# A routed expert kernel: stores of y moved to ScalarE's queue, two wide loads of the adapter matrices, and the routing list one batch earlier

## What was changed

b_parts in DRAM holds rank before adapter, and b_st is loaded from it by two transfers with broadcast (64 and 32 partitions) where there were six of 16 partitions. The stores of y are issued by ScalarE behind its copies; the wait for the fills goes with them. SyncE's queue has the fills, expert loads and copies of x to `out` one after another. PE reads the adapter numbers shortly before their use, not eight at once. `base(2, 1)` comes after the logits, and the list is made in batch 5, not 6. The second half of the last tile's down product goes to a bank of ps_h and no longer waits for the tile before it.

```diff
--- before.py
+++ after.py
@@ -90,7 +90,7 @@
 
 def build(nc, xT, x, wT, w, a_all, b_rows, b_all, experts, consts, late_consts, zeros, out):
     y_rows = nc.dram_tensor("y_rows", (TOKENS, D), F32).ap()
-    b_parts = nc.dram_tensor("b_parts", (2, ADAPTERS, RANK, D), F32).ap()
+    b_parts = nc.dram_tensor("b_parts", (2, RANK, ADAPTERS, D), F32).ap()
 
     start = nc.sbuf_base + (-nc.sbuf_base) % 64
 
@@ -348,10 +348,6 @@
                 for i in range(PAIRS):
                     load_pair(e, i)
 
-            def store_y(tb):
-                sp.wait_ge(y_copied, tb + 1)
-                sp.dma_start(y_rows[tb * P:(tb + 1) * P, :], y_sb[:, tb % Y_SLOTS]).then_inc(y_stored[tb % Y_SLOTS], 16)
-
             def start_out(part):
                 rows = slice(part * 2 * P, (part + 1) * 2 * P)
                 sp.dma_start(out[rows, :], x[rows, :]).then_inc(out_is_x, 16)
@@ -382,52 +378,33 @@
             load_x(3)
             sp.wait_ge(b_lo_done, 1)
             for part in range(2):
-                sp.dma_start(b_parts[part].rearrange("a r n -> (a r) n"), b_hl[:, part].bitcast(F32)).then_inc(b_stored, 16)
+                sp.dma_start(b_parts[part].rearrange("r a n -> a r n"), b_hl[:, part].bitcast(F32)).then_inc(b_stored, 16)
             load_x(4)
             load_x(5)
             sp.wait_ge(b_stored, 32)
             sp.wait_ge(g8_done, 1)
             for part, rows in enumerate((slice(0, 2 * THIRD), slice(2 * THIRD, AROWS))):
-                for g in range(rows.start // RANK, rows.stop // RANK):
-                    sp.dma_start(b_st[g * RANK:(g + 1) * RANK].bitcast(F32), b_parts[part].rearrange("a r n -> r a n")).then_inc(b_in, 16)
+                n = (rows.stop - rows.start) // RANK
+                sp.dma_start(b_st[rows].bitcast(F32).rearrange("p a n -> p (a n)"),
+                             b_parts[part].rearrange("r a n -> r (a n)").unsqueeze(0).to_broadcast([n, RANK, ADAPTERS * D])).then_inc(b_in, 16)
             load_x(6)
             load_x(7)
+            fill(GROUP, 10)
             load_expert(0)
-            store_y(0)
-            store_y(1)
-            fill(GROUP, 10)
-            store_y(2)
-            store_y(3)
             fill(10, BLOCKS)
             load_expert(1)
-            sp.wait_ge(y_filled, 32)
-            store_y(4)
-            store_y(5)
             start_out(0)
+            start_out(1)
             load_expert(2)
+            for part in range(2, BLOCKS // 2):
+                start_out(part)
             group_stored(0)
-            store_y(6)
-            store_y(7)
-            start_out(1)
-            start_out(2)
-            start_out(3)
-            store_y(8)
-            store_y(9)
-            start_out(4)
-            start_out(5)
             group_stored(1)
-            store_y(10)
-            store_y(11)
-            start_out(6)
-            start_out(7)
             sp.wait_ge(list_done, 1)
             load_expert(3)
-            store_y(12)
-            store_y(13)
+            sp.wait_ge(y_done, 12)
             load_expert(4)
             group_stored(2)
-            store_y(14)
-            store_y(15)
             group_stored(3)
             sp.wait_ge(y_done, BLOCKS)
             sp.wait_ge(xa_done, BATCHES)
@@ -469,6 +446,12 @@
                 if tb >= Y_SLOTS:
                     act.wait_ge(y_stored[tb % Y_SLOTS], 16 * (tb // Y_SLOTS))
                 nc.scalar.copy(y_sb[:, tb % Y_SLOTS], ps_y[tb % Y_RING][:]).then_inc(y_copied, 1)
+
+            def store_y(tb):
+                act.wait_ge(y_copied, tb + 1)
+                if tb == GROUP:
+                    act.wait_ge(y_filled, 32)
+                act.dma_start(y_rows[tb * P:(tb + 1) * P, :], y_sb[:, tb % Y_SLOTS]).then_inc(y_stored[tb % Y_SLOTS], 16)
 
             split_x0(0)
             split_wt(0)
@@ -500,17 +483,23 @@
             scale_xa(3)
             copy_y(0)
             copy_y(1)
+            store_y(0)
+            store_y(1)
             split_x(6)
             scale_xa(4)
             split_x(7)
             scale_xa(5)
             copy_y(2)
             copy_y(3)
+            store_y(2)
+            store_y(3)
             scale_xa(6)
             scale_xa(7)
             split_pair(0)
             copy_y(4)
             copy_y(5)
+            store_y(4)
+            store_y(5)
             act.wait_ge(gap_done, 1)
             nc.scalar.activation(gap_exp[:], gap[:], ACT.Exp).then_inc(gap_exp_done, 1)
             split_pair(1)
@@ -520,6 +509,9 @@
                 if tb == 6:
 
                     nc.scalar.activation(silu_in[:], sconst[:, 0:1], ACT.Silu)
+                if tb % 2 == 1:
+                    store_y(tb - 1)
+                    store_y(tb)
                 if tb - 3 < EARLY_PAIRS:
                     split_pair(tb - 3)
 
@@ -534,7 +526,7 @@
 
                         nc.scalar.activation(scaled[:, par, 0:D // 2], ps_o[par][:, 0:D // 2], ACT.Copy, scale=w_tile[:, i])
                         act.wait_ge(t_down, t)
-                        nc.scalar.activation(scaled[:, par, D // 2:D], ps_o[1 - par][:, D // 2:D], ACT.Copy, scale=w_tile[:, i]).then_inc(t_scaled, 1)
+                        nc.scalar.activation(scaled[:, par, D // 2:D], ps_h[1 - par][:, D // 2:D], ACT.Copy, scale=w_tile[:, i]).then_inc(t_scaled, 1)
                     else:
                         nc.scalar.activation(scaled[:, par], ps_o[par][:], ACT.Copy, scale=w_tile[:, i]).then_inc(t_scaled, 1)
 
@@ -887,10 +879,11 @@
             def adapter_of(b):
                 return pe.value_load(adapter_b[0:1, b:b + 1], min_val=0, max_val=ADAPTERS - 1)
 
-            def delta(b, a):
+            def delta(b, a=None):
+                a = adapter_of(b) if a is None else a
                 pe.wait_ge(xa_lo_done, b + 1)
                 if b == 0:
-                    pe.wait_ge(b_in, 16 * 2 * GROUPS)
+                    pe.wait_ge(b_in, 32)
                 rows = b_st[:, bass.ds(a, 1)].rearrange("p a n -> p (a n)")
                 for j in range(2):
                     mm(ps_y[(2 * b + j) % Y_RING][:], xa_st[:, b, j * P:(j + 1) * P], rows, start=False, stop=True).then_inc(y_done, 1)
@@ -929,7 +922,6 @@
                 nc.tensor.transpose(ps_wg[:, c * EXPERTS:(c + 1) * EXPERTS], g8[:, c * P:(c + 1) * P], const(C_EYE, EXPERTS, EXPERTS))
             nc.tensor.transpose(ps_g, g8[:, D:], const(C_EYE, EXPERTS, EXPERTS)).then_inc(w_gate_done, 1)
             base(1, 0, (2, 3))
-            adapter = [adapter_of(b) for b in range(BATCHES)]
             pe.wait_ge(gate_copied, 1)
             for b in range(BATCHES):
                 final = mm(ps_gate[:, b * EXPERTS:(b + 1) * EXPERTS], select[:, b], g_all[:], start=True, stop=True)
@@ -942,39 +934,42 @@
             logits(0)
             first_product(3)
             logits(1)
-            delta(0, adapter[0])
+            delta(0)
             logits(2)
             first_product(4)
             base(1, 1)
             logits(3)
             first_product(5)
-            delta(1, adapter[1])
+            delta(1)
             logits(4)
             first_product(6)
             base(2, 0)
             logits(5)
             first_product(7)
-            base(2, 1)
             logits(6)
             logits(7)
-            delta(2, adapter[2])
+            base(2, 1)
+            delta(2)
             base(3, 0)
             pe.wait_ge(setup_done, 1)
             pe.wait_ge(chosen_done, 1)
             all_chosen = chosen[:].rearrange("p t e -> p (t e)")
             mm(ps_rank, upper[:], all_chosen, start=True, stop=True)
             mm(ps_count, ones[:], all_chosen, start=True, stop=True).then_inc(rank_done, 1)
+
+            late_adapter = [adapter_of(b) for b in (4, 5)]
             base(3, 1)
-            delta(3, adapter[3])
+            late_adapter += [adapter_of(b) for b in (6, 7)]
+            delta(3)
             for b in range(4, BATCHES):
                 base(b, 0)
-                if b == 6:
+                if b == 5:
                     pe.wait_ge(onehots_done, 1)
                     for i in range(ENTRIES):
                         final = mm(ps_list, r_eq[:, i // 2, :, i % 2], q_val[:, i // 2, :, :, i % 2].rearrange("p v t -> p (v t)"), start=(i == 0), stop=(i == ENTRIES - 1))
                     final.then_inc(list_done, 1)
                 base(b, 1)
-                delta(b, adapter[b])
+                delta(b, late_adapter[b - 4])
 
             def split(e):
                 pe.wait_ge(w_lo_done, PAIRS * (e + 1))
@@ -999,10 +994,8 @@
 
             def last_down(t, par, e):
                 for half in range(2):
-                    if half == 1:
-                        pe.wait_ge(t_scaled, t - 2)
                     for n in range(3 * KM):
-                        final = down_product(ps_o[par ^ half], par, e, n, slice(half * D // 2, (half + 1) * D // 2))
+                        final = down_product((ps_o[par], ps_h[1 - par])[half], par, e, n, slice(half * D // 2, (half + 1) * D // 2))
```

## The program it belongs to

```python
# x: (8, 256, 512), float32, 2048 tokens; 8 adapters of rank 16, 8 experts, top 2, M = 256
def cond(x, W, A, Bm, scalings, adapter_idx):          # y, the input of the experts
    H = einsum('btd,od->bto', x, W)
    xa = einsum('btd,brd->btr', x, A[adapter_idx])
    delta = einsum('btr,bor->bto', xa, Bm[adapter_idx])
    return H + delta * scalings[adapter_idx][:, None, None]

def ffn(y, w_gate, wi_0, wi_1, wo):
    logits = y @ w_gate
    top_logits, top_idx = top_k(logits, 2)
    weights = softmax(top_logits)
    # the rows of y sorted by expert, each expert:
    inter = silu(sorted_y @ wi_0[e]) * (sorted_y @ wi_1[e])
    out_sorted = inter @ wo[e]
    # unsorted, and the two rows of a token summed with its weights

out = x + ffn(cond(x, ...), ...)
```

## The kernel as it stood

| | before |
|---|---|
| median of 3 runs | 290.59 us (290.1 to 292.63) |
| profiled execution, its own time | 290.4 us |
| its span in the trace | 288.6 us |
| PE busy | 267.6 us (93%) |
| VectorE, ScalarE, GpSimd busy | 131.3, 125.0, 113.6 us |
| mean granted clock | 0.966 of full speed |
| moved by DMA | 55.08 MB, mean 191 GB/s |
| moved from 52.5 to 78 us, three stretches | 351 to 382 GB/s |
| PE waits for b_st, at 29.6 us | 3.41 us |
| ScalarE's last copy of y ends | 86.2 us |

### Its profile

The page is one execution under the profiler, slowest core; times in us unless marked ns, Lnnn a source line. Parts: engine busy times, 40 slices in busy tenths (PEclk is TensorE's granted clock), DMA queues, the critical chain, the costliest instruction groups (busy, mean ns, idle before and its releaser), DMA issues.

```text
span 288.6 us, 4958 instructions
## 1 busy us (share of the span) xinstructions
PE 267.6 (93%) x1326; PEld 218.0 (76%) x1326; DVE 131.3 (46%) x293; ACT 125.0 (43%) x236; POOL 113.6 (39%) x93
## 2 busy tenths in 40 slices
PE   8978599999985999999999999999999999999980
PEld 4448488888864778788888888888888888888870
DVE  3483433699974766655323232323333333333310
ACT  5363434465125577464333333343334333434331
POOL 0012123000080446646374545365465555552333
PEclk9997879999996999999999999999999999999998
DMA  6999998999998799555656556565476565565255
GB/s 231 417 361 145 286 404 307 328 422 361 333 376 290 246 403 264 104 117 88 131 93 128 90 110 116 125 99 121 79 141 103 112 112 114 91 128 74 37 75 73
DMA packets 18726, 55.08 MB, mean 191 GB/s; under 512 B 2512, under 2 KB 2528, under 8 KB 18352
## 3 DMA queue, kind: packets, MB, share of 16 engines
q0 software_dynamic: 8848, 21.06, 38.3%
q1 hardware_dynamic: 9856, 33.72, 33.7%
HBM read 39.83 MB, written 22.81 MB: 217 GB/s over the span
## 4 chain that ended last, share of the span: by engine, by line
PE 70%; DMA 12%; DVE 10%; ACT 2%; SPq 2%; issue 2%; POOLq 1%; POOL 0%; ACTq 0%
PE bank L992 18%; PE bank L1049 12%; PE bank L1051 12%; PE bank L1050 12%; PE bank L1033 6%; PE bank L872 4%; DMA b_st<-b_parts 4%; DMA yg<-y_rows,idx_g 3%; PE bank L1040 3%; DVE weights L586 3%; DMA b_raw<-in_b_rows 3%; DMA b_parts<-b_hl 2%; DVE q_val L735 1%; PE bank L859 1%; PE bank L903 1%
## 5 line engine op out<-in xcount | busy, mean ns | idle before, releaser
L838 POOL DMA_INDIRECT out<-scaled,idx_s x39 | 61.9, 1587 | 80.4 <-ACT scaled L539 42.7
L1049 PE MATMUL bank<-weights,yt_hi 128*128 x156 | 65.4, 419 | 0.0
L825 POOL DMA_INDIRECT yg<-y_rows,idx_g x39 | 43.6, 1118 | 52.9 <-issue 44.5
L1051 PE MATMUL bank<-weights,yt_hi 128*128 x156 | 61.6, 395 | 0.0
L1050 PE MATMUL bank<-weights,yt_lo 128*128 x156 | 61.5, 394 | 0.0
L992 PE MATMUL bank<-weights,it_hi 128*128 x160 | 55.0, 387 | 0.8 <-ACT scaled L539 0.8
L586 DVE TENSOR_TENSOR yt_lo<-bank,yt_hi 128x512 fp32r<-128x512 f32 x39 | 27.0, 692 | 57.4 <-ACT yt_hi L558 57.4
L558 ACT CAST yt_hi<-bank 128x512 fp32r<-128x512 f32 x39 | 22.9, 587 | 53.4 <-PE bank L1033 53.4
L553 ACT ACTIVATE inter<-bank 128x256 f32<-128x256 f32 x39 | 15.0, 385 | 53.3 <-PE bank L1051 53.3
L776 DVE TENSOR_TENSOR inter<-inter,bank 128x256 f32<-128x256 f32 x39 | 16.4, 420 | 47.6 <-ACT inter L553 47.6
L992 PEld LDWEIGHTS bank<-weights,it_hi 128*128 128x128 f32 x160 | 29.8, 188 | 7.0 <-issue 1.1
(11 more groups left out here) (145 smaller groups left out, 295.0 us busy)
## 6 DMA issues: line engine op xcount, KB each, us to landing
raw<-in_experts SPq DMA_DIRECT2D x24, 512.0 KB, 9.5
y_rows<-y_sb SPq DMA_DIRECT2D x16, 256.0 KB, 5.2
out<-in_x SPq DMA_DIRECT2D x8, 512.0 KB, 6.3
x_raw<-in_xT SPq DMA_DIRECT2D x7, 512.0 KB, 9.2
y_rows<-in_x SPq DMA_DIRECT2D x2, 1536.0 KB, 9.4
b_st<-b_parts SPq DMA_DIRECT2D x6, 256.0 KB, 8.8
wt_raw<-in_wT SPq DMA_DIRECT2D x4, 256.0 KB, 3.9
w_nat<-in_w SPq DMA_DIRECT2D x1, 1024.0 KB, 7.4
```

The source lines that it names most:

```text
L825: pool.indirect_dma_start(yg[:, s], None, y_rows, bass.IndirectOffsetOnAxis(idx_g[:, t:t + 1], 0)).then_inc(yg_in[s], 16)
L838: pool.indirect_dma_start(out, bass.IndirectOffsetOnAxis(idx_s[:, t:t + 1], 0), scaled[:, s], None, compute_op=ALU.add).then_inc(added[s], 16)
L1049: mm(ps_h[par][:], yt_hi[:, par, k], hi(e_up, k), start=(k == 0), stop=False)
L1051: final = mm(ps_h[par][:], yt_hi[:, par, k], lo(e_up, k), start=False, stop=(k == KD - 1))
```

## On the chip

Run time went up by 8.3%.

The changed kernel takes 315.01 us (median, 313.2 to 316.39), the kernel before 290.35 us in the same comparison: a ratio of 1.083, with a 95% interval of 1.075 to 1.092. It is 25 us slower; 277.5 to 289 us had been forecast.

What follows compares the result with a forecast made beforehand. TensorE was taken to bound the kernel through the expert tiles. The sum 6 x 0.6 + 5.5 - 2.3 - 1, plus 2 for the clock, gave near 8 us saved: 282.5 us, range 277.5 to 289.

Steps and rivals of the forecast that it cites:

- only the start of the tile phase counts: Expert tiles, 150 to 280 us: TensorE works 129.34 of 130 us, so gains come only from when and how cleanly they start.
- Two wide loads come near the 351 to 382 GB/s of other stretches: Front, 20 to 33 us: b_st's 1.5 MB takes 4 to 5 us and not 11.
- the term that was to give 6 us: Front: faster b_st and no register loads bring PE to its base products 5 to 8 us earlier; six chances in ten.
- The other case: Loads of b_st: 16 KB rows to shared sources are no faster; the rest beside six chances in ten.
- The eight register loads out of the way bring PE forward: Front: removing 1.86 us of idle PE helps it reach its base products 5 to 8 us earlier, together with faster b_st.
- The list one batch earlier and the bulk loads free 3 to 4 us and 1.7 of clock: Start of the tiles: PE could begin at about 87.5 us, not wait for tile 1's gather at 90.5, and avoid cold products.
- a stall of 2.3 us: The list, one batch forward: PE arrives at about 67 us, but its one-hots end at 69.27; a cost of 2.3 us.
- The net: Start of the tiles: 5.5 us gained, less 2.3 for the stall and 1 for late gathers, plus 2 for the clock.
- Nothing at the tail: End of the kernel: no gain, as the last twelve products already run without a gap.
- ScalarE blocked behind the fills: Stores of y: ScalarE blocks at its fifth store; part of the strongest way to a slower end, then 294 us; slower 0.08.
- copies that stall the ring: Stores share bandwidth with bulk, and copies stall PE's ring of three banks; then 294 us; slower 0.08 overall.
- the sign: Whole kernel: whether the change is faster or slower; faster 0.79, within 1% 0.13, slower 0.08.

## Review

### Why the prediction was wrong

The main cause of the 25 us is the pair of broadcast loads of b_st, the B matrices that `delta` needs. Their outermost dimension is the broadcast count, 4 and 2, and they ran on four and two of the sixteen DMA engines. The load landed at 59.4 us of the span and not at 32.8, and TensorE stood still for it for 31.9 us and not 3.4. Two kernels stored six copies of b_parts, so that the two wide loads need no broadcast. With the copies 16 rows apart, where groups and rows merge into one dimension of 64 and 32, the kernel took 293.2 us; with the copies 17 rows apart, which brings the leading dimension of 4 and 2 back and moves nothing but the place of the copies, 319.2 us. With only the six loads put back it took 295.8 us. With the whole path of b_st put back it took 290.3 us: 24.7 us less, where TensorE's wait for b_st is 24.2 us shorter. The two wide loads and their layout alone, in the kernel before, took 311.0 us in one run.

Point by point:

- TensorE bounds the kernel, so only the start of the tile phase counts: right. From the landing of b_st to the end it is 255.8 us before and 253.1 after; the loss lies ahead of it.
- Two wide loads come near the 351 to 382 GB/s of other stretches and take 4 to 5 us: this is the step that failed. They took 37 us, and the term that was to give 6 us with six chances in ten cost some 25. The rate of a stretch in which many transfers of 128 partitions fill sixteen engines was carried over to two transfers whose shape had not been looked at. The other case, to which four chances in ten were given, was that they are no faster than the six loads; that they could be over seven times slower than foreseen was in no case. Even on sixteen engines 1.5 MB took some 9 us (first packet at 27.1 us, landing at 36.5, with the copies 16 rows apart), about twice what was forecast: 16 KB packets took 1.27 us there and 0.61 us at their best.
- The eight register loads out of the way bring PE forward: they are gone, but PE then waits for b_st instead. With the path of b_st put back it waits 7.7 us for it, where it had waited 1.9 for the registers and 3.4 for b_st; b_st itself landed 1.9 us later in that profile. Together that is 2.4 us more of waiting, not less.
- The list one batch earlier and the bulk loads free 3 to 4 us and 1.7 of clock, against a stall of 2.3 us: a second step that failed, as the path of b_st put back shows. The stall was 2.0 us, as foreseen. But the list behind it took 4.59 us and not 3.04, as the clock had fallen to its lower level (from 72.2 to 75.6 us, behind the stall). With the 2.4 us of b_st these make 5.9 us, about what one batch of y takes PE: the list ended at 76.1 us, where it had ended before, with one more batch still to do. ScalarE's last copy of y ended at 92.1 us and not at 86.2, so PE could not begin the tiles at 87.5. The wait of 4.5 us for the gathers went away mainly because PE came later: the gather of tile 1 landed only 0.5 us sooner, at 89.9 us. The first tiles waited 1.6 and 2.0 us for VectorE, which was busy splitting weights (1.4 before). The first products with expert weights began at 93.96 us, and at 91.26 before; the lower clock of before between 88 and 95 us did go away, which gives some of that back. The net was to be some 4 us with the clock; it was nothing (290.3 us, a ratio of 0.994 to 1.002), and 290.3 is above the forecast range too.
- Nothing at the tail: right. The last twelve products take 1.70 us before and 1.71 after, and follow the same scaling by ScalarE.
- The way to a slower end is ScalarE blocked behind the fills, or copies that stall the ring: neither was seen. PE has no wait for a copy of y, and the fifth store was issued right behind its copies, at 78.7 us, as the fills had landed by 75.6 us even here. The moved stores were not the danger.
- A second cost was not foreseen at all. The new layout of b_parts gives the stores a leading dimension of 8; the two made 18 completion increments and not 32, which is read as eight engines each and one early increment each, and took 6.0 to 6.6 us in the chain of waits where they had taken 4.7. The layout with the six loads costs 5.5 us against the old one with six loads (295.8 and 290.3 us). The profiles show 3.2 us of that as a longer wait for b_st, 10.9 against 7.7 us.

The Trainium skill has a sentence that would have told the sign: in "DMA: Bandwidth & Descriptors", section "Rules for kernel authors", it says that a leading zero-stride broadcast of c copies confines the whole DMA to at most c engines. The two kernels with copies agree (8 increments and 319.2 us with the copies 17 rows apart, 32 increments and 293.2 us with 16), and show that it is the leading count and not the zero stride that does it.

### What to carry to other kernels

Before a transfer is priced, look at the outermost dimension of both of its sides, as the instruction carries it: merging small loads into one with a broadcast or a group in front can shrink sixteen engines to the group's count. In a trace, the number of completion increments of a transfer (8 for the two broadcast loads here, where two loads on sixteen engines gave 32), and a later transfer of the same queue that lands on most engines early and on a few late, give it away. And a transfer that all later work waits for is to be priced by its own kind of packet, not by the mean rate of the queue in a busy stretch.

### What the runs showed of the hardware

More engines did not always move more. A 16 KB packet of b_st took 0.61 us with two engines, writing 16 partitions apart (27 GB/s each); 1.25 us with four engines, whose rows are 16, 32 and 48 partitions apart; 1.27 us with sixteen engines over 64 partitions; and 2.10 us with sixteen engines in the same 16 partitions, where it was six loads of 16 partitions from the new layout. The Trainium skill's "SBUF — State Buffer", section "Door 1: The DMA port swizzle", says that within each half of 64, partitions 32 apart share a port of 27.2 GB/s, and that 16 partitions reach four ports and the first 64 only eight. As an estimate by this page of the Trainium skill, a packet alone on its port takes 0.60 us, one of two 1.20 and one of four 2.41. The first two agree with 0.61 and with 1.25 and 1.27; the third is longer than the 2.10 that the trace has, which may be because successive loads reach other ports while one ends. Transfers to other places ran at full pace on sixteen engines at once. Packets of x into 128 partitions took 0.159 us for 4 KB (26 GB/s for each engine), and packets of x copied from DRAM to `out` 1.21 us for 32 KB (27 GB/s), while b_st's packets of 2 KB into 16 partitions took 0.24 us in the kernel before, where other 2 KB packets into 128 partitions took 0.084 us. So a packet is not slow merely because sixteen engines work. No run moved the destination rows alone, so the port is a reading that fits and not one that is shown; what is shown is that the shared source does not matter, since four engines with distinct sources took 1.22 us.

A transfer on few engines also holds what is queued behind it on just these. x of batch 6 was issued behind b_st: twelve of its sixteen parts landed by 30.2 us and the other four between 44.2 and 60.4 us. So it went with the two fills of 1.5 MB each: 24 of their 32 increments came by 47.3 us and the other eight between 49.2 and 75.6 us.
